# Cross attention layers: the keys' projection, split, store and load put ahead of the queries', and the clearing of the values' tile put behind the first split

**Profile.** How to read it: one execution, slowest core, us unless ns; L and a number is a source line. 1 busy time by engine, 2 the same in 40 slices (tenths; PEclk the granted TensorE clock), 3 DMA queues, 4 the chain that set the end, 5 groups by cost and what they waited for, 6 DMA issues and landing times. The chain is left out here.

```text
span 2902.3 us, 50112 instructions
## 1 busy us (share of the span) xinstructions
PE 2411.0 (83%) x16645; PEld 1528.6 (53%) x16645; DVE 1609.8 (55%) x5026; ACT 1300.8 (45%) x3187; POOL 743.2 (26%) x1014
## 2 busy tenths in 40 slices
PE   6979898878887689872768999876869998899989
PEld 4634444745554244441556676555747775455553
DVE  4757773146666677743026665452347775777730
ACT  4615553135553155545226667421326554255442
POOL 0122211444434222200643332123621112222100
PEclk9969998979998588985789999987979999799989
DMA  2023224220000222212340000243420000322200
GB/s 74 2 75 84 84 66 151 53 74 30 30 30 1 75 80 78 76 32 67 87 95 1 1 2 1 88 87 99 138 77 2 2 2 22 94 71 75 64 18 15
DMA packets 131073, 159.70 MB, mean 55 GB/s; under 512 B 23139, under 2 KB 93292, under 8 KB 129669
## 3 DMA queue, kind: packets, MB, share of 16 engines
q1 hardware_dynamic: 115240, 132.18, 15.7%
q0 software_dynamic: 12976, 23.22, 3.1%
q10 hardware_dynamic: 2624, 1.32, 0.3%
HBM read 120.16 MB, written 37.79 MB: 54 GB/s over the span
## 5 line engine op out<-in xcount | busy, mean ns | idle before, releaser
L723 DVE CUSTOM_DVE_ANT_0 L3x_ps_ring<-L3x_ps_ring,L3x_mask_q 128x512 f32<-128x512 f32 x256 | 173.9, 708 | 67.6 <-PE L3x_ps_ring L961 52.1
L726 DVE TENSOR_REDUCE L0x_mx<-L0x_ps_ring 128x1 f32<-128x512 f32 x256 | 166.7, 686 | 70.6 <-PE L0x_ps_ring L961 69.6
L726 DVE TENSOR_REDUCE L1x_mx<-L1x_ps_ring 128x1 f32<-128x512 f32 x256 | 166.2, 685 | 61.9 <-PE L1x_ps_ring L961 61.0
L854 ACT ACTIVATE L3x_p_ring<-L3x_ps_t 128x1024 f32<-128x1024 f32 x128 | 131.0, 1024 | 143.4 <-PE L3x_ps_t L1000 143.1
L854 ACT ACTIVATE L1x_p_ring<-L1x_ps_t 128x1024 f32<-128x1024 f32 x128 | 130.3, 1025 | 122.8 <-PE L1x_ps_t L993 122.0
L854 ACT ACTIVATE L0x_p_ring<-L0x_ps_t 128x1024 f32<-128x1024 f32 x128 | 130.3, 1025 | 105.5 <-PE L0x_ps_t L993 105.0
L1376 ACT ACTIVATE L2a_probs<-L2a_ps_s,L2a_top 128x256 f32<-128x256 f32 x256 | 117.8, 472 | 79.1 <-DVE L2a_top L1326 79.1
L993 PE MATMUL L3x_ps_t<-L3x_q_stack,L3x_k_stack 75*128 75x256 bf16 x512 | 123.4, 277 | 5.5 <-ACT L3x_p_ring L854 5.4
L1000 PE MATMUL L3x_ps_t<-L3x_mask_k,const_ident_bf 128*128 128x256 bf16 x512 | 123.0, 277 | 0.0
L961 PE MATMUL L1x_ps_ring<-L1x_k_stack,L1x_q_stack 72*128 72x512 bf16 x256 | 104.0, 431 | 22.1 <-DVE L1x_mx L726 16.1
L1376 ACT ACTIVATE L3a_probs<-L3a_ps_s,L3a_top 128x128 f32<-128x128 f32 (+1 forms) x256 | 104.0, 422 | 39.6 <-DVE L3a_top L1322 37.5
(11 more groups left out here) (711 smaller groups left out, 6248.7 us busy)
## 6 DMA issues: line engine op xcount, KB each, us to landing
L0x_k_stack<-L0x_k_dram SPq DMA_DIRECT2D x96, 96.0 KB
L1x_k_stack<-L1x_k_dram SPq DMA_DIRECT2D x96, 96.0 KB
L3x_k_stack<-L3x_k_dram SPq DMA_DIRECT2D x96, 96.0 KB
L0f_w<-L0f_in_w SPq DMA_DIRECT2D x32, 256.0 KB
L1a_rk_wide<-L1a_rk_dram SPq DMA_DIRECT2D x8, 1024.0 KB, 4.5
L1f_w<-L1f_in_w SPq DMA_DIRECT2D x32, 256.0 KB
kept_x<-ctxT SPq DMA_DIRECT2D x24, 256.0 KB, 3.4
L0x_q_stack<-L0x_q_dram SPq DMA_DIRECT2D x96, 48.0 KB
```

The lines of the kernel that those rows point to most:

```text
L723: dve.tensor_tensor_reduce(bank, bank, mask_q[:, qt, :], 1.0, 2 * MASKED, ALU.add, ALU.max, accum_out=mx[:, qt, h:h + 1]).then_inc(took_se ...
L726: dve.tensor_reduce(mx[:, qt, h:h + 1], bank, AX, ALU.max).then_inc(took_sem(n), 1)
L854: act.activation(pr, pt, ACT.Exp, scale=scale).then_inc(exp_done.sem, 1)
```

**Starting point.**

| what | us |
|---|---|
| median of 3 runs (2900.14 to 2912.33) | 2906.24 |
| the profiled execution: its time | 2904.09 |
| its span | 2902.3 |
| TensorE busy in the span | 2411.0 (83%) |
| VectorE busy | 1609.8 (55%) |
| ScalarE busy | 1300.8 (45%) |
| GpSimd busy | 743.2 (26%) |
| L0x, one later pass (238 to 271 of the span): TensorE busy | 29.54 of 33.00 |
| the same: VectorE, ScalarE, GpSimd busy | 25.58, 19.57, 7.61 |
| L0x, before the first scores: VectorE's two `xn` operations (L644), from the start of the first to the end of the second | 3.57 |
| L0x, element 1: the same two operations | 0.59 |

**Reference program.**

```python
xn = _layernorm(x)                       # (8, 256, 128)
q = (xn  @ Wq.T + bq).reshape(8, 256, 16, 8)
k = (ctx @ Wk.T + bk).reshape(8, 512, 16, 8)
v = (ctx @ Wv.T + bv).reshape(8, 512, 16, 8)
s = einsum('bqhd,bkhd->bhqk', q, k) * 8 ** -0.5      # masked in L3x
x = x + (_softmax(s) v, heads joined) @ Wo.T + bo
```

**Change tried.** In `order_by_slots` the item k goes from unit 5 to unit 3, x from the end of unit 2 to the end of unit 3, and q8 from unit 4 to unit 5. For element 0 SyncE stores the keys' parts before the queries'; for every element it loads the keys' stacks before the queries'. GpSimd clears the values' tile `v` behind the split of element 0's keys, not behind its first `rstd`. The filler matmuls ahead of the first transposes go from 10 to 8.

```diff
--- before.py
+++ after.py
@@ -279,7 +279,8 @@
         n_ready = 3
         ready = sem("ready")
 
-        items = [("x", None, "act")]
+        items = [("k", c, "act") for c in range(nkc)] if small else []
+        items += [("x", None, "act")]
         if mask_each:
             items += [("some", 0, "act")]
         if latent:
@@ -289,7 +290,7 @@
         else:
             for c in range(nqc):
                 items += [("q", c, "dve" if rope or mask_each else "act")]
-        for c in range(nkc):
+        for c in range(0 if small else nkc):
             items += [("k", c, "dve" if rope else "act")]
         early = len(items) if small else 0
         vblk = max(1, nkt * vcols // BANK)
@@ -421,12 +422,12 @@
 
             after_scores = {0: [("negate", 1, 0)], 1: [("ln", 0, 2)], 3: [("outputs", 3, -1)], 7: [("outputs", 0, 0)],
                             8: [("negate", 0, 1)], 12: [("outputs", 1, 0)], 15: [("outputs", 2, 0)]}
-            between = {2: [("values_second", 3, -1)], 3: [("item", item("m", 1), 0)], 4: [("item", item("q8"), 2)],
-                       5: [("item", item("k"), 2)], 6: [("values_second", 0, 0), ("item", item("norm", 0), -1)],
+            between = {2: [("values_second", 3, -1)], 3: [("item", item("m", 1), 0), ("item", item("k"), 2)],
+                       5: [("item", item("q8"), 2)], 6: [("values_second", 0, 0), ("item", item("norm", 0), -1)],
                        7: [("item", item("norm", 1), -1)], 8: [("item", item("headsT"), -1)], 9: [("project", 0, -1)],
                        10: [("values_first", 1, 0)], 11: [("values_second", 1, 0)], 14: [("values_second", 2, 0)]}
-            at_end = {1: [("ln_rest", 0, 2), ("stack", 3, 1), ("values_first", 3, -1)], 2: [("item", item("x"), 2)],
-                      3: [("item", item("v"), 1)], 5: [("split", 0, 2), ("values_first", 0, 0)], 9: [("add", 0, -1)],
+            at_end = {1: [("ln_rest", 0, 2), ("stack", 3, 1), ("values_first", 3, -1)], 3: [("item", item("x"), 2), ("item", item("v"), 1)],
+                      5: [("split", 0, 2), ("values_first", 0, 0)], 9: [("add", 0, -1)],
                       10: [("item", item("m", 0), 1)], 11: [("stack", 0, 2)], 12: [("stack", 1, 2)], 13: [("stack", 2, 2), ("values_first", 2, 0)]}
             first = {a: n for n, (kind, a, who) in enumerate(items) if kind == "s"}
             slots = []
@@ -537,12 +538,16 @@
                                 masks_in.sem, 16)
                     if kind == "split":
 
+                        if isinstance(b, int) and b == 0:
+                            wait_step(sp, k_split, b, 4)
+                            sp.dma_start(k_dram[:].rearrange("i p k -> p i k"), parts["k"][:]).then_inc(k_stored.sem, 16)
                         wait_step(sp, q_split, b, 4)
                         sp.dma_start(q_dram[0:3].rearrange("i p k -> p i k"), parts["q"][:]).then_inc(q_stored.sem, 16)
                         sp.dma_start(q_dram[3:5].rearrange("i p k -> p i k"), parts["q"][:, 0:2, :]).then_inc(
                             q_stored.sem, 16)
-                        wait_step(sp, k_split, b, 4)
-                        sp.dma_start(k_dram[:].rearrange("i p k -> p i k"), parts["k"][:]).then_inc(k_stored.sem, 16)
+                        if not (isinstance(b, int) and b == 0):
+                            wait_step(sp, k_split, b, 4)
+                            sp.dma_start(k_dram[:].rearrange("i p k -> p i k"), parts["k"][:]).then_inc(k_stored.sem, 16)
                     if kind == "item" and small and items[k][0] == "m":
 
                         half = items[k][1]
@@ -559,16 +564,16 @@
                         heads = slice(QUARTER * k, QUARTER * (k + 1))
                         if not (isinstance(b, int) and b < 2):
                             wait_step(sp, t_full, b - 2, QUARTER * (k + 1))
+                        wait_step(sp, k_stored, b, 16)
+                        for a in range(3):
+                            sp.dma_start(k_stack[24 * a:24 * a + 24, par, heads],
+                                         k_dram[:].rearrange("i (d h) k -> (i d) h k", h=H)[:, heads]
+                                         ).then_inc(stacked[k].sem, 16)
                         wait_step(sp, q_stored, b, 32)
                         for a in range(3):
                             sp.dma_start(q_stack[24 * a:24 * a + 24, par, heads],
                                          q_dram[a:a + 3].rearrange("i (d h) k -> (i d) h k", h=H)[:, heads]
                                          ).then_inc(stacked[k].sem, 16)
-                        wait_step(sp, k_stored, b, 16)
-                        for a in range(3):
-                            sp.dma_start(k_stack[24 * a:24 * a + 24, par, heads],
-                                         k_dram[:].rearrange("i (d h) k -> (i d) h k", h=H)[:, heads]
-                                         ).then_inc(stacked[k].sem, 16)
 
                 if cross:
                     passes(sp, step)
@@ -585,8 +590,6 @@
                         wait_step(pool, ln_done, b, QT * 2 + 1)
                         pool.tensor_tensor(rstd[:], mean_var[:, :, 1], const["minus_half"][:, 0:QT],
                                            ALU.pow).then_inc(ln_pool.sem, 1)
-                        if isinstance(b, int) and b == 0:
-                            pool.memset(v[:], 1.0).then_inc(ready, 1)
                     if kind == "split":
 
                         for quarter in stacked:
@@ -596,6 +599,8 @@
                             split(pool, "q", q_split, b)
                         taken(pool, b, item("k"))
                         split(pool, "k", k_split, b)
+                        if isinstance(b, int) and b == 0:
+                            pool.memset(v[:], 1.0).then_inc(ready, 1)
                     if kind == "item" and rope and items[k][0] in "qk":
 
                         if k == 1:
@@ -875,7 +880,7 @@
                         bank = ps_ring[:, bank_of[n], :]
                         if kind == "x":
                             if isinstance(b, int) and b == 0:
-                                keep_clock(pe, const, bank, 10)
+                                keep_clock(pe, const, bank, 8)
                             wait_step(pe, ln_done, b, 3 * QT + 1)
                             for t in range(QT):
                                 last = pe.transpose(bank[:, t * P:(t + 1) * P], xn[:, t, :], const["ident"][:])
@@ -911,6 +916,8 @@
                         elif kind == "k":
                             if cross:
                                 wait_step(pe, src_loaded, b, 16)
+                            if small and isinstance(b, int) and b == 0:
+                                ahead.loaded(pe)
                             if latent:
                                 taken(pe, b, item("lat"))
                                 last = pe.matmul(bank[:, 0:S], k_up[:, a, :], lat[:, 0, :], start=True, stop=True)
```

**Effect.** Change in run time: +1.6%.

The changed kernel takes 2951.98 us (median of 9 runs) against 2904.05 us (median of 10) beside it: the ratio is 1.016, with a 95% interval of 1.0141 to 1.0178. One of the nine stood at 5080 us and is left out of the ratio. The change makes the kernel 1.6% slower. The profiled execution took 2959.77 us, its span is 2958.0 us, 55.7 longer than before.

What follows compares the result with a forecast made beforehand. First scores wait for the clearing and 24 fillers: 2.5, about 2 and 4.3 us later, plus about 1 us per layer for queries, together 9 to 12; other passes, TensorE busy 29.54 of 33.00 us, 0. Forecast 2916 us, range 2906 to 2926.

Steps and rivals of the forecast that it cites:

- Start of each layer: Ahead of first scores in L0x, L1x, L3x: clearing behind key split, then 24 fillers; 2.5, about 2, 4.3 us later.
- A hold of the queries' split by the clearing: Ahead of the first scores: if clearing holds VectorE's split as it held xn, query loads end about 1 us later per layer.
- The other passes: Passes behind the start: same matmuls in another order, TensorE busy 29.54 of 33.00 us; 0, with 5 us to either side.
- way to the other side: Stack loads set first score; earlier split gives 2 us in two layers, 0.3 us less waits in 24 passes: 2896 us.

Runs made afterwards that it cites:

- the control: The kernel before with only VectorE's negation of the first half's maxima moved one unit later (unit 8 to 9): 2879.08 us, ratio 0.9895.

**Why the prediction was wrong.**

The prediction was 2916 us, in a range of 2906 to 2926, with the likeliest outcome no change; measured were 2952 us and 1.6% slower.

**The cause.** The change is slower because its new order of items is paid in the eight passes of each of the three layers. From the first to the last score matmul the layers grew by 45.2 us of the 55.7 that the profiled spans differ; another 9.5 us are the start of each layer. In the traces the loss shows as short waits of TensorE and as clock. One such wait is a collision: the later query projection moves GpSimd's split of the next element's keys back into VectorE's negation of the maxima, a cast goes from 0.17 to 1.01 us, and TensorE waits 1.77 us instead of 0.93 ahead of unit 9's scores. At full clock this is 0.9 us of a pass of L3x: with the negation moved one unit the pass lost 1.01 us in the changed kernel and 0.11 in the one before. Another is a wait for a PSUM bank: the keys' projection now stands three results ahead of the values' in a ring of three banks, and the values' waits 0.2 to 0.4 us in five or six passes of each layer. And the clock falls: behind a wait of 1.79 us the granted clock was 0.50 for 6.8 us, and over the scores of the first layer the mean went from 0.88 to 0.84.

**How sure the shares are.** The timed runs divide the 1.6% so. With the negation moved out of the split's way in both kernels and the clearing of v put back behind rstd, the new order still cost 1.0% (0.9996 of before against 0.9895, margin 0.4): the largest share. It is shown for the query projection, which moved alone in the kernel before cost 0.88% (margin 0.29), 0.83% (margin 0.39) there with the negation out of the way, and 0.54% (margin 0.36) in the changed kernel with the negation out of the way and the clearing put back (0.9996 against 0.9942). The keys' projection and the normalised x gave 0.47% (margin 0.41), together with the changed order of the loads, which no run tells apart. The late clearing of v is 0.3% (1.0026 against 0.9996, margin 0.3). The collision by itself is 0.3% with a margin of 0.4: moving the negation took the changed kernel from 1.016 to 1.0026, but the same move took the kernel before to 0.9895. The profiles would give it 18 us (0.9 us in some twenty passes), which lies within that margin. Why the late query projection costs so much, and how the clock's loss is to be divided among the waits, stays open.

**Start of each layer: right.** The prediction said that the clearing, put behind the key split, would make the 24 fillers end last, and gave 2.5, 2 and 4.3 us for the three layers. Measured were 2.0, 2.2 and 5.3 us, and the first score stands right behind the fillers. In L3x the fillers took 8.29 us where 7.4 was assumed. With the clearing put back the three layers started 10.0 us sooner, so all of it returned, and the first scores waited for a load again.

**A hold of the queries' split by the clearing: wrong, without weight.** The prediction let the clearing hold VectorE's split of the queries and added 1 us a layer. The three split operations that ran beside the clearing in L0x took 0.42 us each, as ever; what was held was the first one (0.74 us in L0x, 1.35 in L3x), by GpSimd's own split. As the fillers ended last, neither counted.

**The other passes: the step that failed.** The prediction said that in the passes behind the start the same matmuls run in another order and counted 0, with 5 us to either side; measured were 45.2 us between the profiles. It read the room from TensorE's busy share, and asked of no item what it starts on another engine. The trace of before had a part of the answer: GpSimd's split ended at 255.34 and the negation began at 255.84, so moving the query projection behind it by one unit had half a microsecond of slack. It also held the hint at what such a meeting costs: `xn` took 3.57 us beside the clearing and 0.59 elsewhere, which the prediction used for the start of the layer only. Its way to the other side, 0.3 us of waits less in each of 24 passes and 2896 us in all (its own terms, if the 2 us are for each of two layers, give 2895), let the new places take waits away; they added some.

**The clock: left out.** The prediction priced every wait at its own length. A move of one VectorE step, worth 0.11 us of a full-clock pass in L3x, made the kernel before 1.05% faster, 32 us; in L0x and L1x the mean clock rose from 0.88 and 0.87 to 0.90. In L3x's passes at full clock the new order even gained 0.1 us, yet its first two passes lost 4.3 us at lower clocks (0.55 and 0.85 against 0.59 and 0.90); both compare kernels with the negation moved.

**What to carry to other kernels.**

Before an item is moved in a software-pipelined order, follow what it starts on the other engines and see what stands there at the new time: GpSimd's operations beside VectorE's small casts above all, and the slack in us between them. Count too how many results stand between a projection and the next one that takes its bank. Where TensorE is as busy as here (29.5 of 33 us), price a new wait by the granted clock behind it, not only by its length. And where an experiment repairs the changed kernel, make the same edit in the kernel before: here the control turned a seemingly complete explanation into a part of one.

**What the runs showed of the hardware.**

- What GpSimd holds up depends on the kind of operation on both sides. Beside the clearing (a MEMSET), two `tensor_scalar` of 128x128 f32 took 3.57 us instead of 0.60, but `tensor_tensor` operations of 128x256 with two SBUF inputs took their usual 0.42. Beside GpSimd's `tensor_tensor`, a `tensor_scalar` of 16 columns took up to 1.09 us and a first split operation of VectorE with two SBUF inputs 1.35. The reductions, which read PSUM, kept 0.68 us throughout. By the Trainium skill, page "SBUF — State Buffer", section "SBUF: two separate sides", a VectorE operation with two SBUF inputs contends only with a GpSimd operation that reads SBUF; both observations agree with it.
- The holder is hardly slowed: GpSimd's last split operation took 1.18 us beside the held cast and 1.15 without.
- A wait of 1.79 us was followed by 6.8 us at half clock in one pass, and one of 0.93 us by none. The same kind of wait, 1.77 us, in the next pass had a mean clock of 0.75 behind it in the next 6.81 us. So such a wait doesn't have one price.
